# Masked attention scores of rows 0 to 3 kept in PSUM until the exponential

### Which function is being tuned?

```python
# x: 2 batches x 1024 tokens x 512; 32 query heads, 8 key/value heads, head size 128
xn = _layernorm(x)
# attention, with int4 weights: w = (qw - 8) * scales, one scale per 128 inputs
q, k = rope(xn @ wq), rope(xn @ wk);  v = xn @ wv
scores = einsum('bhqd,bhkd->bhqk', q, k) / sqrt(128), masked causally
attn = softmax(scores);  ctx = einsum('bhqk,bhkd->bhqd', attn, v)
x + ctx @ wo + (xn @ W_base.T + b_base + lora(xn, top 2 of 8 experts))
```

### What does the change do?

For rows 0 to 3 the masked scores are written back to the PSUM bank that holds the scores, instead of to `probs` in SBUF. The exponential reads the bank with a step (t k b order) and writes `early` contiguously; before, it read `probs` contiguously and wrote `early` with a step. The bank counts as empty when the exponential is done, both in the planner and in TensorE's wait. Preferences and durations of the planner are as they were.

```diff
     if kind == "project" and step[2] == "v":
         return ("vt", step[1], step[3])
+    if kind == "scores" and step[2] < 4:
+        return ("exp", *step[1:])
     return {"scores": ("max", *step[1:]), ...
...
                 if i < 4:
-                    row = row.rearrange("p (t b k) -> p t b k", t=i + 1, b=4)
-                    to = early[:, at].rearrange("p (t k b) -> p t b k", t=i + 1, b=4)
+                    row = score_place(u, i).rearrange("p (t b k) -> p t k b", t=i + 1, b=4)
+                    to = early[:, at].rearrange("p (t k b) -> p t k b", t=i + 1, b=4)
                 nc.scalar.activation(to, row, ACT.Exp, bias=negmax[:, i:i + 1], scale=-1.0,
                                      accum_out=sums[:, i:i + 1]).then_inc(exp_done, 1)
...
-                nc.vector.tensor_tensor_reduce(probs[:, prob_at[i]:prob_at[i + 1]], score_place(u, i), mask_row[:, TOKENS - n:TOKENS],
+                masked = probs[:, prob_at[i]:prob_at[i + 1]] if i >= 4 else score_place(u, i)
+                nc.vector.tensor_tensor_reduce(masked, score_place(u, i), mask_row[:, TOKENS - n:TOKENS],
                                                -1.0, -MASKED, ALU.add, ALU.min, negmax[:, i:i + 1]).then_inc(negmax_ready, 1)
...
-                    if kind == "scores":
+                    if kind == "scores" and before[2] < 4:
+                        if seen.new(exp_done, exp_at["exp", *before[1:]]):
+                            pe.wait_ge(exp_done, exp_at["exp", *before[1:]])
+                    elif kind == "scores":
                         if seen.new(negmax_ready, max_at["max", *before[1:]]):
                             pe.wait_ge(negmax_ready, max_at["max", *before[1:]])
```

### What did one profiled run look like?

One profiled execution on the slowest core, in us unless ns is written; L12 is line 12 of the kernel. 1 busy time (PEld: TensorE's weight loads), 2 busy tenths in 40 slices (PEclk: granted clock), 3 DMA queues, 4 the chain that ended last, 5 costly groups with the idle time before them and its releaser, 6 DMA issues.

```text
span 321.9 us, 5549 instructions; the slowest of 8 cores (316.5 to 321.9 us)
## 1 busy us (share of the span) xinstructions
PE 299.5 (93%) x1751; PEld 247.0 (77%) x1753; DVE 250.9 (78%) x574; ACT 255.3 (79%) x556; POOL 231.4 (72%) x273
## 2 busy tenths in 40 slices
PE   7899799999999999998999999989998999998763
PEld 3448479877887898787888888879887987987552
DVE  3962867899969896988698869976987879977415
ACT  1499682869989998897979797988997898896531
POOL 2687986787896899588959796889577946942810
PEclk9999789999999999999999999999999999999978
DMA  7786550266334653464347444535453523554202
GB/s 194 228 249 158 175 149 2 65 171 191 97 94 101 178 154 99 92 177 123 105 113 151 130 130 109 156 98 135 123 141 96 163 63 70 164 141 102 55 0 67
DMA packets 49646, 40.28 MB, mean 125 GB/s; under 512 B 4816, under 2 KB 39248, under 8 KB 49616
## 3 DMA queue, kind: packets, MB, share of 16 engines
q1 hardware_dynamic: 49472, 39.75, 46.7%
q10 hardware_dynamic: 144, 0.17, 0.4%
HBM read 26.79 MB, written 0.52 MB: 85 GB/s over the span
## 4 chain that ended last, share of the span: by engine, by line
PE 31%; SPq 20%; ACT 15%; DVE 10%; DMA 9%; POOL 9%; issue 5%; POOLq 0%; ACTq 0%; DVEq 0%
SPq L810 13%; PE ring L1448 8%; PE O_ps L1443 7%; PE ring L1443 7%; PE ring L1449 6%; ACT ring L1111 6%; DMA moved<-probs 5%; ACT early L1062 4%; SPq L786 3%; ACT moved_high L998 3%; SPq L800 3%; POOL W L895 2%; DMA landed<-in_b_t 2%; DVE stats L1172 1%; DVE probs L1335 1%
## 5 line engine op out<-in xcount | busy, mean ns | idle before, releaser
L1448 PE MATMUL ring<-xnT_high,W 128*128 128x512 f32 (+1 forms) x256 | 90.0, 365 | 4.7 <-ACT ring L1106 2.0
L1449 PE MATMUL ring<-xnT_low,W 128*128 128x512 f32 (+1 forms) x256 | 84.4, 343 | 0.0
L1106 ACT ACTIVATE ring<-ring,ratios 128x512 f32<-128x512 f32 x96 | 60.3, 674 | 15.1 <-PE ring L1449 14.6
L1111 ACT ACTIVATE ring<-ring,ratios 128x256 f32<-128x256 f32 x160 | 63.8, 461 | 4.0 <-PE ring L1449 3.7
L1448 PEld LDWEIGHTS ring<-xnT_high,W 128*128 128x128 f32 x256 | 48.8, 191 | 21.2 <-ACT ring L1106 8.4
L895 POOL TENSOR_SCALAR W<-landed 128x512 fp32r<-128x512 int32 x80 | 49.8, 622 | 16.6 <-PE ring L1449 7.0
L1328 DVE CUSTOM_DVE_ANT_0 probs<-ring,mask_row 128x128 f32<-128x128 f32 (+3 forms) x64 | 47.2, 746 | 18.0 <-PE ring L1443 17.6
L913 POOL TENSOR_TENSOR rope_a<-rope_a,rope_b 128x512 f32<-128x512 f32 x32 | 41.3, 1290 | 18.8 <-DVE rope_b L1312 16.5
L1449 PEld LDWEIGHTS ring<-xnT_low,W 128*128 128x128 f32 x256 | 49.2, 192 | 3.4
L940 POOL TENSOR_TENSOR moved_low<-moved,moved_high 128x512 fp32r<-128x512 f32 x32 | 40.7, 1284 | 8.7 <-ACT moved_high L998 8.0
L1448 PE MATMUL ring<-ctx_high,W 128*128 128x256 f32 x128 | 35.5, 306 | 4.9 <-ACT ring L1111 2.5
(11 more groups left out here) (141 smaller groups left out, 699.5 us busy)
## 6 DMA issues: line engine op xcount, KB each, us to landing
landed<-in_qw_q SPq DMA_DIRECT2D x32, 256.0 KB, 3.6
landed<-in_qw_o SPq DMA_DIRECT2D x32, 256.0 KB, 3.3
moved<-probs SPq DMA_DIRECT2D x128, 64.0 KB, 2.1
R_sb<-rinv_rows SPq DMA_DIRECT2D x64, 64.0 KB, 2.1
probs<-in_x SPq DMA_DIRECT2D x4, 512.0 KB, 7.4
landed<-in_qw_k SPq DMA_DIRECT2D x8, 256.0 KB, 3.4
landed<-in_qw_v SPq DMA_DIRECT2D x8, 256.0 KB, 3.1
landed<-in_w_base_t SPq DMA_DIRECT2D x4, 256.0 KB, 4.2
```

What stands on the lines that cost most here:

```text
L1106: nc.scalar.activation(bank, bank, ACT.Copy, scale=by).then_inc(rescaled, 1)
L1111: done = nc.scalar.activation(bank[:, two(n)], bank[:, two(n)], ACT.Copy, scale=by)
L1448: nc.tensor.matmul(dst, weights, high, start=first, stop=True, skip_group_check=True)
L1449: return nc.tensor.matmul(dst, weights, low, start=False, stop=True, skip_group_check=True)
```

### How long did it take before?

| | |
|---|---|
| median of 3 runs | 320.32 us (319.4 to 321.73) |
| profiled execution, its own time | 323.65 us |
| its span on the slowest core | 321.9 us (316.5 to 321.9 over the cores) |
| PE busy | 299.5 us (93%) |
| DVE busy | 250.9 us (78%) |
| ACT busy | 255.3 us (79%) |
| POOL busy | 231.4 us (72%) |

### What did the forecast say?

TensorE was taken to bound the kernel overall, with the chain of waits inside units running through ScalarE and SyncE's transfers. The sum was 320.3 - 5 (ScalarE's gain) + 2 (hold and order) = 317.3 us, range 311.5 to 325.5.

### Did it help?

Slower: a run takes 2.5% more time than it did.

The changed kernel takes 328.93 us (median of 4 runs) against 321.02 us before: the ratio is 1.0246, 95% interval 1.0186 to 1.0306. It is slower by about 8 us.

What follows compares the result with a forecast made beforehand.

Steps and rivals of the forecast that it cites:

- ScalarE's exponentials get shorter: Rows 0 to 3 on ScalarE: 800 to 990 ns expected at 512 columns, 300 to 490 ns less than 1288.
- the price of the step: ScalarE's stepped read of PSUM in the exponentials: at most about 200 ns at 512 columns, judged from the V_turned copy.
- the 6 to 10 us that were counted: ScalarE's expected saving over the whole kernel, from 0.75 to 1.2 us a unit in eight units.
- About 5 us of that reach the end: Of ScalarE's 6 to 10 us, 5 us shorten the kernel, as TensorE leaves little room and SyncE's issues stay.
- 2 us for the longer hold and the shifted order: Charge of 2 us for PSUM banks held until the exponential ends and for the planned order shifting on every engine.
- The strongest way to slower: A tenth of 32 bank holds' 83 us delays TensorE, ScalarE's gain falls off the path: about 328 us; slower overall 0.28.

### Why was the prediction wrong?

317.3 us was predicted, with a gain of 1%; 328.93 us was measured against 321.02 us. The main cause of the slowdown is the other order of work and choice of banks that the planner made once it was told that the banks of rows 0 to 3 come free later. The kernel before with that entry alone, every operation and every rule for a wait on the chip as they were, took 332.29 us against 321.17 us: 11.1 us more. The new operations then gave 3.4 us back (328.93 us).

- **ScalarE's exponentials get shorter: right, but the price of the step was read wrong.** The prediction expected 800 to 990 ns at 512 columns in place of 1288; 749 ns was measured, so the gain was larger than its range. It had put the 99 ns by which the copy of the values (`V_turned`) out of PSUM is longer than a plain copy down to the half of its calls that read with a step, and so allowed the step up to 200 ns. In the trace of the kernel before, the eight stepped calls took 718 ns on average and the eight unstepped ones 701. The 32 exponentials became 11.2 us shorter in sum. ScalarE's busy time fell by 7.1 us, from 255.3 to 248.2 us, inside the 6 to 10 us that were counted: the instructions overlap, and at 512 columns the time from the start of one to the start of the next fell only from 1.08 to 0.67 us.
- **About 5 us of that reach the end: near, but not the whole account.** In the order of the changed kernel the operations of before took 332.29 us and the new ones 328.93 us, 3.4 us less with the cost of the hold already in it.
- **2 us for the longer hold and the shifted order: this step failed.** The prediction noted that the order shifts on every engine while the planner's preferences (the constants that say when each kind of work is wanted) stay, and priced that together with the hold at 2 us, with nothing to size the order's share. The order alone cost 11.1 us. Two things were missed. First, the order of before is a good one for its preferences, and leaving it costs time for other reasons too: with 0.010 us taken off five constants of the planner, no bank held and no operation changed, the kernel took 329.73 us against 321.73 us. The planner's simulation, which needs no run on the chip, says the same: it ends at 302.7 us before, at 313.4 us with the entry and at 308.1 us with the five constants moved. Second, the two terms exclude each other. In the old order the hold cost 7.5 us of TensorE's waiting for these exponentials (327.35 us with the change made and the old order kept); in the new order that waiting is nil, and the price is the order.
- **The strongest way to slower: right in size by luck, wrong in the way.** It named banks held by rows 0 to 3 that TensorE waits for, and 328 us. The time came out there, but in the changed kernel TensorE never waits for an exponential of rows 0 to 3; that mechanism ran only where the old order was kept, with 327.35 us. What the profile shows instead is small and scattered: 3 us more of TensorE's waiting for GpSimd's `moved_low`, all of it in the last unit, and, as a sign of the other order rather than a loss by itself, 10 us more idle time of ScalarE ahead of the exponentials of rows 4 to 7 (6.3 to 16.1 us); in the one unit looked at, row 4's matmuls no longer follow row 3's. Where each of the 11.1 us is lost is not shown.

Whether holding the banks in the plan costs anything beyond the loss of the order of before is answered by one pair only: with the same 0.010 us off the constants, the changed kernel took 326.21 us and the unchanged one 329.73 us. In that pair the change is a gain of 1%, so the hold need not cost time where the planner knows of it. But it is a pair in which the planner's simulation charges the entry next to nothing (308.1 us without it, 308.2 with it, where the constants of before give 302.7 and 313.4), so it does not say what the hold costs in general. Two orders of the unchanged operations beside the first were timed, both 8 to 11 us slower; that every other order costs as much is not shown, and new preferences for the changed kernel were not tried. The planner's duration for the exponential was not out of date: it counts 0.71 us for 512 columns (`costs` in the kernel), near the 0.67 us of the changed kernel.

### What carries over to other kernels?

Where a program makes the order of the work, an edit to one of its inputs is two changes: the one in the diff and a new order everywhere. Charge the loss of the old order first. Where the planner simulates, read its own end time with and without the edit: here 302.7 and 313.4 us, close to the 11.1 us measured (the five moved constants it puts at 5.4 us, where 8.0 were measured). The loss can also be measured without the change, by moving constants of the planner by an amount that means nothing: here 8 us of 321, more than the 3.4 us that the change itself was worth. And test an edit of operations in the old order and in a nudged one, or the order's cost is taken for the edit's.

### What did the runs show of the hardware?

ScalarE's stepped access (neighbouring elements not next to each other in memory) cost time in SBUF, on either side, and hardly any in PSUM. At 512 columns the exponential took 1288 ns with a stepped write of SBUF, 1301 ns with a stepped read of SBUF, and 749 ns with the stepped read of PSUM. From 128 to 512 columns that is 1.98 ns a column (526 to 1288), 2.00 (533 to 1301) and 0.97 (378 to 749), beside 0.70 to 0.82 for an unstepped exponential from 640 to 1024 columns (883 to 1153 ns in the trace before, 843 to 1157 after). A copy of 512 columns out of PSUM took 718 ns with the step and 701 without.

The stepped read is the dearer of the two in SBUF, though start to end they take the same: at 512 columns ScalarE started its next instruction 1.08 us after the start of an exponential with a stepped write, and 1.24 us after one with a stepped read. With the read stepped in place of the write, ScalarE's busy time rose from 255.3 to 258.7 us and the kernel took 2.7 us more (323.91 against 321.17 us).

The Trainium skill, SBUF — State Buffer, section "Door 1: The DMA port swizzle", says that SBUF has lines of 16 bytes and that each access to a new line pays. By that rule a step of 16 bytes, as in the write, and one of 128 bytes, as in the read, pay at every column, and the trace agrees: 1288 and 1301 ns at 512 columns, where an unstepped exponential of 640 took 883 ns.

VectorE's write of the masked scores into PSUM cost next to nothing: its instruction took 692 ns into SBUF and 686 into PSUM at 512 columns, 417 and 438 at 256.
